# Row degrees moved out of the adjacency matrix, x loaded ahead of the weights, and the residual sum moved to GpSimd

## The edit

The degree factors leave the matrix: r of the inner index multiplies x where x is split into x_hi and x_lo, and r of the outer index multiplies the GCN's sum where it leaves PSUM (r_add: two scalar_tensor_tensor of 128x256 in place of one tensor_tensor of 128x512). at_hi (now on ScalarE) and at_lo are split straight from the first transpose; the row scaling and the second transpose are gone. adj is loaded in two halves, and both halves of the first x follow ahead of the weights, the second into o[:, 2:4]. wg is split with the other weights on ScalarE and GpSimd. The masks are made after the first x is split. At the first step TensorE aggregates by halves of x. GpSimd adds o to yb (y + beta), the last sum of ln2_add takes yb in place of o, the residual sums on VectorE are gone, and the third norm works in o, which is stored; res is gone, and o_add waits for the store before it.

```diff
-    LN1_STEPS, LN2_STEPS = 12, 34
+    LN1_STEPS, LN2_STEPS = 12, 32
...
+        def x_tiles(b, h):
+            return o[:, 2:4, :] if b == 0 and h == 1 else x_raw[:, :, :]
+        def x_ready(b, h):
+            return (x_late, 16) if b == 0 and h == 1 else (x_loaded, 16 * h + 16 if b == 0 else upto(32, b, 16 * h))
+        def first_step(i):
+            return isinstance(i, int) and i == -2
...
-        weights = [(as_stacked(wq_hi)[:, c, g], as_stacked(wq_lo)[:, c, g], by_head(wq_raw)[:, c, g])
+        weights = [(wg_hi[:, :, :], wg_lo[:, :, :], wg_raw)] + [(as_stacked(wq_hi)[:, c, g], as_stacked(wq_lo)[:, c, g], by_head(wq_raw)[:, c, g])
...
         def _(sp):
-            sp.dma_start(adj_raw, adj.rearrange("(t p) m -> p t m", p=P)).then_inc(adj_loaded, 16)
+            for h in range(2):
+                tiles = slice(2 * h, 2 * h + 2)
+                sp.dma_start(adj_raw[:, tiles, :], adj.rearrange("(t p) m -> p t m", p=P)[:, tiles, :]).then_inc(adj_loaded[h], 16)
+            sp.dma_start(x_raw[:, :, :], x_v[0][:, 0:2, :]).then_inc(x_loaded, 16)
+            sp.dma_start(o[:, 2:4, :], x_v[0][:, 2:4, :]).then_inc(x_late, 16)
...
-                    sp.dma_start(out_v[index(b)], res[:, :, :]).then_inc(stored, 16)
+                    sp.dma_start(out_v[index(b)], o[:, :, :]).then_inc(stored, 16)
...
         def _(pe):
-            pe.wait_ge(const_step, T)
-            for m in range(T):
-                for t in range(T):
-                    last = nc.tensor.transpose(ps[:, 4 + m, t * P:(t + 1) * P], adj_row[:, t, m * P:(m + 1) * P], ident[:, :])
-            last.then_inc(row_t_made, 1)
-            pe.wait_ge(consts_made, 1)
-            pe.wait_ge(w_lo_set, len(weights))
+            for h in range(2):
+                pe.wait_ge(adj_loaded[h], 16)
+                for m in range(T):
+                    for t in range(2 * h, 2 * h + 2):
+                        last = nc.tensor.transpose(ps[:, m, t * P:(t + 1) * P], adj_raw[:, t, m * P:(m + 1) * P], ident[:, :])
+                    if h == 1:
+                        last.then_inc(adj_t_made, 1)
...
-                        aggregate(first, (s - 7) // 2, (s - 7) % 2)
+                        c, half = ((s - 7) % 2, (s - 7) // 2) if first_step(i) else ((s - 7) // 2, (s - 7) % 2)
+                        aggregate(first, c, half)
...
         def _(act):
+            def at_hi_part(m):
+                act.wait_ge(adj_t_made, m + 1)
+                nc.scalar.activation(at_hi[:, m, :], ps[:, m, :], ACT.Copy).then_inc(at_hi_set, 1)
+            at_hi_part(0)
+            at_hi_part(1)
+            act.wait_ge(deg_step, 4)
             nc.scalar.activation(deg_root[:, :], deg[:, :], ACT.Sqrt).then_inc(root_made, 1)
+            at_hi_part(2)
+            at_hi_part(3)
...
         def _(dve):
+            def at_lo_part(m):
+                dve.wait_ge(at_hi_set, m + 1)
+                nc.vector.tensor_tensor(at_lo[:, m, :], ps[:, m, :], at_hi[:, m, :].bitcast(f32),
+                                        ALU.subtract).then_inc(at_set, 1)
...
-                    nc.vector.tensor_copy(x_hi[:, t, :], raw).then_inc(x_hi_set, 1)
+                    nc.vector.tensor_scalar(x_hi[:, t, :], raw, d_inv[:, t:t + 1], None, ALU.mult).then_inc(x_hi_set, 1)
...
-                    nc.vector.tensor_tensor(x_lo[:, t, :], raw, x_hi[:, t, :].bitcast(f32),
-                                            ALU.subtract).then_inc(x_split, 1)
+                    nc.vector.scalar_tensor_tensor(x_lo[:, t, :], raw, d_inv[:, t:t + 1], x_hi[:, t, :].bitcast(f32),
+                                                   ALU.mult, ALU.subtract).then_inc(x_split, 1)
...
-                    nc.vector.tensor_tensor(y[:, parity(b), tiles, :].rearrange("p t d -> p (t d)"), ps[:, misc_bank(h), :],
-                                            xb[:, tiles, :].rearrange("p t d -> p (t d)"), ALU.add).then_inc(r_set, 1)
+                    for n in range(2):
+                        t = 2 * h + n
+                        last = nc.vector.scalar_tensor_tensor(y[:, parity(b), t, :], ps[:, misc_bank(h), n * D:(n + 1) * D],
+                                                              d_inv[:, t:t + 1], xb[:, t, :], ALU.mult, ALU.add)
+                    last.then_inc(r_set, 1)
...
-                    wait(dve, ln2_step, upto(LN2_STEPS, minus(b, 1), 21))
+                    wait(dve, stored, upto(16, b, 0))
...
+                    dve.wait_ge(yo_set, upto(2, b, h + 1))
...
-                        nc.vector.scalar_tensor_tensor(res[:, t, :], res[:, t, :], rstd[1][:, t:t + 1], o[:, t, :],
+                        nc.vector.scalar_tensor_tensor(o[:, t, :], o[:, t, :], rstd[1][:, t:t + 1], yb[:, parity(b), t, :],
                                                        ALU.mult, ALU.add).then_inc(ln2_step, 1)
-            def ln2_residual(b, h):
...
-                    if s in (1, 3, 5, 6):
+                    if s in (1, 3, 5, 6) and not (first_step(i) and s < 5):
                         split_x(minus(i, -2), (1, 3, 5, 6).index(s))
+                    if s == 6 and first_step(i):
+                        make_masks()
+            for t in range(2):
+                split_x(0, t)
+            for m in range(1, T):
+                at_lo_part(m)
             run(dve, step)
...
+            def add_o(b, h):
+                if live(b):
+                    pool.wait_ge(o_set, upto(2, b, h + 1))
+                    tiles = slice(2 * h, 2 * h + 2)
+                    nc.gpsimd.tensor_tensor(yb[:, parity(b), tiles, :], yb[:, parity(b), tiles, :], o[:, tiles, :],
+                                            ALU.add).then_inc(yo_set, 1)
...
+                    if s in (3, 6):
+                        add_o(minus(i, 2), s // 6)
```

More of the change, by code:

```diff
@@ L117, in gcn_attention_resnorm_kernel @@
         o = sb("o", [P, T, D])
-        res = sb("res", [P, T, D])
         neg_max = sb("neg_max", [P, 2, TILES])
@@ L133, in gcn_attention_resnorm_kernel @@
         wg_raw, wp_raw = yb_flat[:, 0:C, :], yb_flat[:, C:2 * C, :]
-        deg, deg_pos, deg_root, d_inv = (sums[:, n * T:(n + 1) * T] for n in range(4))
+        d_inv = sb("d_inv", [P, T])
+        deg, deg_pos, deg_root = (sums[:, n * T:(n + 1) * T] for n in range(3))
         ps = ctx.enter_context(nc.psum_tensor("ps", [P, 8, N], f32))
         ST, SA, AV, MISC = 0, 3, 5, 6
-        adj_loaded, w_loaded, x_loaded, stored = (sem(n) for n in ("adj_loaded", "w_loaded", "x_loaded", "stored"))
+        w_loaded, x_loaded, stored = (sem(n) for n in ("w_loaded", "x_loaded", "stored"))
+        x_late = sem("x_late")
+        adj_loaded = [sem(f"adj_loaded{h}") for h in range(2)]
         q_loaded, k_loaded = ([[sem(f"{n}_loaded{p}{g}") for g in range(G)] for p in range(2)] for n in "qk")
@@ L145, in gcn_attention_resnorm_kernel @@
         ident_made, ones_made, deg_step, root_made = (sem(n) for n in ("ident_made", "ones_made", "deg_step", "root_made"))
-        adj_t_made, row_t_made, const_step, consts_made = (
-            sem(n) for n in ("adj_t_made", "row_t_made", "const_step", "consts_made"))
+        adj_t_made, at_hi_set, at_set, consts_made = (
+            sem(n) for n in ("adj_t_made", "at_hi_set", "at_set", "consts_made"))
         w_hi_set, w_lo_set = sem("w_hi_set"), sem("w_lo_set")
@@ L163, in gcn_attention_resnorm_kernel @@
             sem(n) for n in ("row_max", "c_step", "c_rows_set", "ln1_step", "y_set", "ln2_step", "res_set"))
-        yb_set, xb_set = sem("yb_set"), sem("xb_set")
+        yb_set, xb_set, yo_set = sem("yb_set"), sem("xb_set"), sem("yo_set")
         block = ctx.enter_context(nc.Block())
@@ L230, in load_x @@
                     free, biased = ahead(sp, upto(T, b, 2 * h)), ahead(sp, upto(2, b, h))
-                    sp.wait_ge(adj_loaded, 16)
                     wait(sp, x_split, free)
@@ L262, in store @@
                     given = ahead(sp, upto(T, b, T))
-                    sp.wait_ge(adj_loaded, 16)
                     sp.wait_ge(res_set, given)
-                    sp.dma_start(out_v[index(b)], res[:, :, :]).then_inc(stored, 16)
+                    sp.dma_start(out_v[index(b)], o[:, :, :]).then_inc(stored, 16)
             def step(i):
-                load_x(minus(i, -2), 0)
+                if not first_step(i):
+                    load_x(minus(i, -2), 0)
                 load_c(minus(i, 1), 1)
-                load_x(minus(i, -2), 1)
+                if not first_step(i):
+                    load_x(minus(i, -2), 1)
                 load_stack(minus(i, -1), 0, 0)
@@ L292, in _ @@
             pe.wait_ge(ident_made, 2)
-            pe.wait_ge(adj_loaded, 16)
-            for m in range(T):
-                for t in range(T):
-                    last = nc.tensor.transpose(ps[:, m, t * P:(t + 1) * P], adj_raw[:, t, m * P:(m + 1) * P], ident[:, :])
-            last.then_inc(adj_t_made, 1)
-            pe.wait_ge(const_step, T)
-            for m in range(T):
-                for t in range(T):
```

(69 more changed lines are left out.)

8 lines of the change are left out of this document (2 added, 6 removed).

## What the kernel has to compute

```python
deg = adj.sum(axis=1); r = where(deg > 0, rsqrt(deg), 0)
norm_adj = adj * r[:, None] * r[None, :]
y = layernorm(x + einsum('nm,bmo->bno', norm_adj, x @ w_gcn) + b_gcn)
q, k, v = split(y @ w_qkv)                       # 8 heads of 32
attn = softmax(where(adj == 0, -inf, q k^T * scale))
o = (attn @ v) @ w_proj + b_proj
ln = layernorm(o) * gamma + beta
out = layernorm(y + o + ln)
```

## The kernel as it stood

| what | before |
|---|---|
| time, median of 3 runs | 965.57 us |
| the profiled execution's own time; its span | 966.81 us; 965.0 us |
| TensorE (PE) busy | 878.4 us, 91% |
| VectorE (DVE) busy | 785.5 us, 81% |
| ScalarE (ACT) busy | 753.1 us, 78% |
| GpSimd (POOL) busy | 97.1 us, 10% |
| TensorE busy from 167 to 900 us, the steady batches | 713.48 of 733 us |
| TensorE busy from 0 to 25 us; from 935 to 966 us | 7.32 us; 12.41 us |
| adj landed: first instruction on it | 6.55 us |
| weights landed: first instruction on them | 13.32 us |
| GpSimd, sum of 128x512 (L896), mean | 1.294 us |
| ScalarE, z_hi copy of 128x512 (L505), the first | 0.60 us |
| store of a batch: issue to landing, median | 3.2 us |

### One profiled run, no edit

How to read it: one execution, slowest core, us unless ns; L and a number is a source line. 1 busy time by engine, 2 the same in 40 slices (tenths; PEclk the granted TensorE clock), 3 DMA queues, 4 the chain that set the end, 5 groups by cost and what they waited for, 6 DMA issues and landing times.

```text
span 965.0 us, 15492 instructions
## 1 busy us (share of the span) xinstructions
PE 878.4 (91%) x4672; PEld 545.2 (56%) x4672; DVE 785.5 (81%) x2393; ACT 753.1 (78%) x1869; POOL 97.1 (10%) x82
## 2 busy tenths in 40 slices
PE   3576899999999999999999999999999999999882
PEld 2465655656665655656565665656565665645331
DVE  6438785888888898989888898988888898887867
ACT  2015888888888888888888888888888888898971
POOL 6102020110100111010001111010011111010100
PEclk9876999999999999999999999999999999999997
DMA  4074926446563626456563626556562626455001
GB/s 130 25 104 58 124 41 89 57 67 100 77 100 54 86 58 87 83 67 100 77 100 50 87 53 92 86 67 100 77 97 49 87 56 89 67 77 79 2 23 43
DMA packets 48850, 71.51 MB, mean 74 GB/s; under 512 B 4992, under 2 KB 23424, under 8 KB 48768
## 3 DMA queue, kind: packets, MB, share of 16 engines
q1 hardware_dynamic: 48768, 70.54, 47.8%
HBM read 11.27 MB, written 8.39 MB: 20 GB/s over the span
## 4 chain that ended last, share of the span: by engine, by line
PE 72%; DVE 11%; ACT 3%; issue 3%; DMA 1%; DVEq 0%; SPq 0%
PE ps L288 23%; PE ps L452 11%; PE ps L436 10%; PE ps L439 10%; PE ps L416 10%; PE ps L319 8%; DVE neg_s L732 3%; DVE y L775 2%; ACT neg_s L549 1%; DVE stats L739 1%; ACT pt L541 1%; DVE yt_lo L679 1%; DMA q_stack<-c_rows 1%; DVE x_lo L656 1%; PE ps L424 0%
## 5 line engine op out<-in xcount | busy, mean ns | idle before, releaser
L549 ACT ACTIVATE neg_s<-neg_s,neg_max 128x512 f32<-128x512 f32 x512 | 368.6, 722 | 52.2 <-DVE neg_max L732 50.5
L732 DVE CUSTOM_DVE_ANT_0 neg_s<-ps,negmask 128x512 f32<-128x512 f32 x512 | 332.7, 687 | 70.2 <-PE ps L416 35.4
L541 ACT ACTIVATE pt<-ps 128x512 f32<-128x512 f32 x512 | 274.8, 592 | 19.4 <-PE ps L439 19.4
L439 PE MATMUL ps<-q_stack,k_stack 98*128 98x512 f32 x512 | 269.0, 583 | 2.4 <-DMA q_stack<-c_rows 2.2
L436 PE MATMUL ps<-negmask_t,ident_b 128*128 128x512 bf16 x512 | 199.4, 389 | 6.9 <-ACT pt L541 6.8
L416 PE MATMUL ps<-k_stack,q_stack 96*128 96x512 f32 x512 | 172.0, 411 | 8.1 <-DVE neg_max L732 6.5
L452 PE MATMUL ps<-pt,v 128*32 128x512 f32 x1024 | 137.0, 608 | 0.0
L416 PEld LDWEIGHTS ps<-k_stack,q_stack 96*128 96x128 f32 x512 | 98.3, 193 | 41.5 <-DVE neg_max L732 16.8
L436 PEld LDWEIGHTS ps<-negmask_t,ident_b 128*128 128x128 bf16 x512 | 49.4, 96 | 119.7 <-issue 85.7
L439 PEld LDWEIGHTS ps<-q_stack,k_stack 98*128 98x128 f32 x512 | 102.6, 200 | 3.5 <-DMA q_stack<-c_rows 3.0
L549 ACT ACTIVATION_READ_ACCUMULATOR neg_s<-neg_s,neg_max 128x1 f32 x512 | 100.4, 196 | 0.0
(11 more groups left out here) (94 smaller groups left out, 1368.2 us busy)
## 6 DMA issues: line engine op xcount, KB each, us to landing
q_stack<-stage_hi SPq DMA_DIRECT2D x64, 256.0 KB, 6.7
k_stack<-stage_hi SPq DMA_DIRECT2D x64, 256.0 KB, 8.2
x_raw<-in_x SPq DMA_DIRECT2D x32, 256.0 KB, 2.9
q_stack<-stage_lo SPq DMA_DIRECT2D x32, 256.0 KB, 5.6
k_stack<-stage_lo SPq DMA_DIRECT2D x32, 256.0 KB, 9.7
out<-res SPq DMA_DIRECT2D x16, 512.0 KB, 3.2
pt<-in_adj SPq DMA_DIRECT2D x1, 1024.0 KB, 5.8
q_stack<-c_rows SPq DMA_DIRECT2D x64, 8.0 KB, 1.8
```

What stands on the lines that cost most here:

```text
L439: nc.tensor.matmul(ps[:, bank, :], k_stack[parity(b)][0:KC, h, m * P:(m + 1) * P], q_stack[parity(b)][0:KC, h, :], start=False, stop=True) ...
L541: nc.scalar.activation(pt[:, u % PT_RING, n, :], ps[:, st_bank(u, n)[0], :], ACT.Exp).then_inc(p_exp, 1)
L549: nc.scalar.activation(neg_s[:, k % MS_RING, :], neg_s[:, k % MS_RING, :], ACT.Exp, bias=neg_max[:, parity(b), col], scale=-1.0, accum_out ...
L732: nc.vector.tensor_tensor_reduce(out=neg_s[:, k % MS_RING, :], in0=ps[:, SA + (k if k < 4 else k + 1 if k < 20 else k + 2) % 2, :], in1=ne ...
```

## On the chip

About level: a run takes 0.31% less time than it did.

The changed kernel takes 962.91 us (median of 16 runs, 961.46 to 965.00) beside 965.70 us for the kernel before (16 runs): the ratio is 0.9969, 95% interval 0.9960 to 0.9978. Timed twice more, each time beside the kernel before, its ratio was 0.9938 (0.9925 to 0.9950) and 0.9956 (0.9941 to 0.9971). So it is faster by 0.3 to 0.6%, 3 to 6 us. The prediction had 9.9 us.

A forecast was written before the change was run, and what follows sets the result against it. The prediction took TensorE to bound the middle (busy 713.48 of 733 us), its work unchanged, so the gain must come from start and end: 965.6 - 13.4 + 1.5 + 2.0 = 955.7 us, range 952 to 960.

The forecast's parts named there:

- the start: Before the first y sum: matrix split after one transpose, x's halves early; first y sum near 26.1, 13.4 us earlier.
- the steady batches: Each steady batch: y's sum as four instructions and the scaled split cost 0.1 us a batch, 1.5 in all.
- the end: VectorE's last chain: two residual adds go, 1.37; last o sum waits some 3.4 us for the store; 2.0 lost.
- taking the residual sums off VectorE costs nothing: Steady batches: VectorE loses two residual adds of 0.68 us, where it has room; nothing charged for it.
- gaps absorb y's longer sum: Steady batch on VectorE: y's sum grows some 0.4 us; gaps of 0.45 and 0.17 behind it absorb that.
- strongest way to the other side: Each of 15 batches: y's sum costs 0.4 us, store wait 0.7; 16 us, time 970; slower by over 0.2%: 0.04.

## Review

### Why the prediction was wrong

**What happened, in short.** Forecast were 955.7 us: 13.4 won at the start, 1.5 lost in the steady batches, 2.0 lost at the end. Measured were 962.91. The start won about what was forecast. Most of what is missing was lost where nothing was charged: GpSimd's sum of y and beta, which the change lets start earlier, now runs beside a small VectorE subtraction and holds it up. With that sum made to wait for the subtraction the kernel took 957.73 us, beside 962.74 for the changed kernel and 966.48 for the kernel before, all on one chip. Its ratio to the kernel before, 0.9902 (0.9888 to 0.9915), is close to the forecast's (955.7 by 965.57 is 0.9898).

**The step that failed: taking the residual sums off VectorE costs nothing.** The prediction said that VectorE loses two residual sums of 0.68 us where it has room, and charged nothing for it, nor anything for the last two full steps; it did not ask what starts earlier when these sums are gone. GpSimd's sum y + beta waits until the second norm's last sum has read the buffer yb. Before, that was the residual sum, a slot later; now it is the norm's own last step, right ahead of c_parts, the end of three small instructions on 128x16 from which TensorE's transpose of the softmax constants comes. The timelines of one steady batch of the changed kernel, VectorE and then GpSimd:

```profile
523.05 0.88 DVE L813 SCALAR_TENSOR_TENSOR o<-o,rstd,yb 128x256 f32<-128x256 f32 x2
...
524.05 0.17 DVE L724 CAST c_parts<-c_col 128x16 fp32r<-128x16 f32 x1
524.25 1.14 DVE L726 TENSOR_TENSOR c_parts<-c_col,c_parts 128x16 fp32r<-128x16 f32 x1
525.32 0.68 DVE L745 CUSTOM_DVE_ANT_0 neg_s<-ps,negmask 128x512 f32<-128x512 f32 x1
```

```profile
524.07 1.29 POOL L920 TENSOR_TENSOR yb<-y,beta 128x512 f32<-128x512 f32 x1 [12.10 <-DVE o L813]
```

In the kernel before the same subtraction takes 0.17, and GpSimd's sum comes 2.8 us later:

```profile
533.44 0.17 DVE L713 TENSOR_TENSOR c_parts<-c_col,c_parts 128x16 fp32r<-128x16 f32 x1
```

```profile
536.25 1.30 POOL L906 TENSOR_TENSOR yb<-y,beta 128x512 f32<-128x512 f32 x1 [16.60 <-DVE res L810]
```

The subtraction ends 0.03 us after GpSimd's sum, in this step and in the 13 others that have one. The Trainium skill, page "SBUF — State Buffer", section "Who interferes with whom", says that a VectorE instruction with two inputs in SBUF contends with a GpSimd instruction that reads SBUF, and that the order in which they are issued decides which of them blocks. The traces here agree: 1.14 us beside a sum that began 0.18 earlier, 0.17 us without one.

What it cost depends on the stretch. The measure is the lead: how much sooner than in the first trace of the kernel before VectorE comes to the same row maximum. Over the steady batches, where TensorE still has the aggregation of another batch to do, the lead falls by 2.4 to 2.7 us in the changed kernel and by 1.3 to 1.4 with GpSimd's sum held back: some 0.1 us a batch. In the last two full steps there is no aggregation left, and TensorE's transpose waits for the row maximum that stands right behind the subtraction on VectorE. The transpose's rows in these two steps in the kernel before, in the changed kernel, and with the sum held back:

```profile
859.01 0.27 PE L424 MATMUL ps<-ident,c_parts 128*32 128x128 f32 x1 [0.97 <-DVE neg_max L732]
...
906.07 0.27 PE L424 MATMUL ps<-ident,c_parts 128*32 128x128 f32 x1 [1.24 <-DVE neg_max L732]
```

```profile
852.09 0.27 PE L438 MATMUL ps<-ident,c_parts 128*32 128x128 f32 x1 [1.85 <-DVE neg_max L745]
...
900.01 0.27 PE L438 MATMUL ps<-ident,c_parts 128*32 128x128 f32 x1 [2.12 <-DVE neg_max L745]
```

```profile
849.89 0.27 PE L438 MATMUL ps<-ident,c_parts 128*32 128x128 f32 x1 [0.97 <-DVE neg_max L745]
...
895.77 0.27 PE L438 MATMUL ps<-ident,c_parts 128*32 128x128 f32 x1 [1.22 <-DVE neg_max L745]
```

The wait grows by 0.9 in both steps, and in this trace TensorE's granted clock then falls to its low level, 1.2 GHz, in part of the window behind each. The windows (the clock stands third from the end, as the mean of the window: 1.00 is 2.4 GHz throughout), first the changed kernel, then the one with the sum held back:

```profile
852.00:858.00 6.00, 5.91 (x23) 2.86 (x24) 4.87 (x15) 5.67 (x14) 1.28 (x1) 0.72 0.42 51
900.00:906.00 6.00, 5.99 (x23) 2.72 (x23) 4.79 (x15) 5.59 (x15) 1.28 (x1) 0.72 0.01 3
```

```profile
848.00:854.00 6.00, 4.91 (x29) 1.85 (x22) 5.03 (x18) 5.95 (x16) 1.27 (x1) 1.00 0.91 109
895.00:901.00 6.00, 5.13 (x25) 2.39 (x26) 5.10 (x16) 5.38 (x14) 1.98 (x2) 1.00 0.01 3
```

From the ninth slot of the first of these steps to the last row maximum the lead falls by 2.0 to 2.4 in three traces of the changed kernel and rises by 1.2 in two of the other: 3.2 to 3.6 us for the two steps. (It rises because the trace of the kernel before that is the measure lost 1.5 us there at the low clock, by chance: its second trace did not.) With 1.3 in the steady batches that is 4.5 to 4.9, and the timed difference is 5.0. Of the 3.2 to 3.6 the wait itself has 0.9 in each step; the rest goes with the low clock: with o in two buffers, whose trace has the longer wait and no low stretch there, the loss was 1.7. That the clock falls because of the longer wait is likely, not shown by itself. The six traces with the longer wait have 2, 2, 2, 2, 1 and 0 low stretches in these steps, and six traces of kernels whose wait is the short one and whose start is the new one have none. But the first trace of the kernel before, with the short wait, has one at 875, and in one trace of the changed kernel the first stretch came at 866 us, 16 us behind the wait.

**The start: right.** The prediction put the first y sum 13.4 us earlier; it came 12.70 earlier (39.58 to 26.88), and the transposes of y behind it 12.15 earlier (46.31 to 34.16). The aggregation began at 13.06 where 12.4 was forecast, and the weights' low parts ended at 23.9 where 24 was forecast; the aggregation itself was done sooner than forecast, and TensorE waited 3.25 us for these parts. At the end of the first full step the lead was between 10.3 and 12.4 from trace to trace of kernels with this start, in part by where TensorE's low clock fell; the kernel before moves by 1.6 there itself. So in the changed kernel's three traces the term is worth 11.7 in the mean by the first trace of the kernel before, and 13.3 by the second, where 13.4 was forecast.

**The steady batches: forecast 1.5, measured 2.4 to 2.7.** The prediction said that gaps absorb y's longer sum, and gave 0.1 us a batch with the scaled split of x. The first was right: with y's sum as one instruction, which leaves the outer degree factor out, the lead's fall stayed 2.6, and the time fell by 0.4 us. The scaled split has some 1.4 to 1.7, about the whole term: with a plain split, which leaves the inner degree factor out of batches 1 to 15, the fall was 1.0, and the time was 2.7 us lower. The collision has the other 1.2 to 1.4, for which the prediction had nothing. In steady batches x_hi takes 0.51 us in place of 0.47 and x_lo 0.48 in place of 0.43 in the mean, and two of the four tiles stand on the stretch of VectorE that y and its split wait behind.

**The end: the mechanism right, its size off by 0.5.** Forecast: two residual sums less (1.37), o's sum 3.4 later behind the store, 2.0 lost. The chain shows 2.91 for the store, and 1.5 was lost. A second buffer for o took the store off the path and was worth 2.9 at the end; in the time it was worth 1.4 alone and 2.4 beside the held-back sum. The prediction's strongest way to the other side had this wait cost 0.7 us, and y's longer sum 0.4, in each of 15 batches. In the steady batches neither cost was seen: with the second buffer the lead fell by 3.0 there, no less than without it.

**Summed.** By the lead, in the mean of the changed kernel's three traces: 11.7 at the start, less 2.6 in the steady batches, less 2.2 in the last two full steps, less 1.5 at the end, is 5.4 us. By the second trace of the kernel before it is 13.3, less 2.8, 3.7 and 1.5, the same sum within 0.1. The medians of the timed runs differ by 2.8, 6.0 and 3.7; the traced executions of the changed kernel were 0.3 to 1.4 us quicker than their medians, and that of the kernel before 1.1 slower. With the residual part of the change left out the kernel took 956.10 us beside 966.01 before: moving the residual sum to GpSimd and norming in place was the part that lost. With the inner degree factor put into the matrix at the start, o in two buffers, GpSimd's sum held back and the first GCN product waiting for its own weight alone the kernel took 952.64 us, 13.4 below the kernel before and the fastest of all.

### What to carry to other kernels

When an instruction goes from an engine that is not the bottleneck, ask what its end released: the work behind it starts earlier, on another engine, beside other work than before. Lay GpSimd's new start times over VectorE's instructions with both inputs in SBUF, the shortest too, and see whether one that TensorE waits for now starts just behind; a wait that puts GpSimd's work after it is one line, and here it was worth 5.0 us where a second buffer was worth 2.4. Count the last steps of a software pipeline apart, because the work that hides a wait in the steady batches has run out there.

### What the runs showed of the hardware

A subtraction of 0.17 us took 1.14 beside a GpSimd sum of 1.29 that began 0.18 earlier, and a 128x256 copy of 0.29 took 1.24 beside one that began 0.20 earlier (in the fastest kernel): the price was about what was left of the other's length, not the instruction's own. The row maxima, which read PSUM and one tile of SBUF, were not slowed: in the changed kernel the one at 500.49 took 0.69 us beside GpSimd's sum from 500.44 to 501.72. And a single trace can place TensorE's low clock 1.5 us better or worse: two traces of the kernel before differ by that much at 113 and at 875 us, while their spans differ by 0.1 us.
